# An attention and mixture-of-experts kernel: the first row gather moved into the attention block, and own buffers for the last tile

**Profiler page.** How to read it: one execution, slowest core, us unless ns; L and a number is a source line. 1 busy time by engine, 2 the same in 40 slices (tenths; PEclk the granted TensorE clock), 3 DMA queues, 4 the chain that set the end, 5 groups by cost and what they waited for, 6 DMA issues and landing times.

```text
span 3256.7 us, 46843 instructions
## 1 busy us (share of the span) xinstructions
PE 3115.6 (96%) x15456; PEld 1610.8 (49%) x15457; DVE 1721.5 (53%) x2851; ACT 1289.4 (40%) x1299; POOL 592.3 (18%) x502
## 2 busy tenths in 40 slices
PE   6799999995999999999999999999999999999997
PEld 3455555553454554454554454554444554545553
DVE  3576767764554444555444546454455444554432
ACT  3444434422343343444433434353344433443421
POOL 0022333322111111111111111111111111111111
PEclk8899999997999999999999999999999999999998
DMA  4123222244555555566655656665566655555432
GB/s 150 65 104 111 98 104 98 98 161 138 148 166 139 155 148 155 172 172 168 191 148 155 174 142 195 191 174 155 146 171 168 192 148 155 153 163 143 116 59 58
DMA packets 210440, 468.03 MB, mean 144 GB/s; under 512 B 57762, under 2 KB 57762, under 8 KB 210115
## 3 DMA queue, kind: packets, MB, share of 16 engines
q0 software_dynamic: 45856, 152.33, 20.9%
q10 hardware_dynamic: 94576, 225.46, 20.7%
q1 hardware_dynamic: 69938, 89.38, 8.3%
HBM read 354.64 MB, written 112.46 MB: 143 GB/s over the span
## 4 chain that ended last, share of the span: by engine, by line
PE 74%; DMA 1%; issue 0%; ACT 0%; DVE 0%; SPq 0%; POOL 0%; POOLq 0%
PE psG L1166 23%; PE psU L1166 23%; PE psY L1188 23%; PE psX L1172 4%; PE psA L1179 2%; DMA acc<-y,idxs 0%; DMA idxs<-slots 0%; DMA idxg<-slots 0%; DMA xg<-xn_tab,idxg 0%; DVE y L1113 0%; ACT y L1047 0%; ACT xT L1036 0%; SPq L962 0%; POOL acc L1004 0%; SPq L963 0%
## 5 line engine op out<-in xcount | busy, mean ns | idle before, releaser
L1166 PE MATMUL psG<-W,xT 128*128 128x512 f16 x3456 | 771.4, 380 | 2.8 <-ACT xT L1036 2.8
L1188 PE MATMUL psY<-W,aT 128*128 128x512 f16 x3456 | 769.4, 379 | 1.7 <-ACT aT L1040 1.7
L1166 PE MATMUL psU<-W,xT 128*128 128x512 f16 x3456 | 769.4, 379 | 0.0
L1166 PEld LDWEIGHTS psG<-W,xT 128*128 128x128 f16 x3456 | 338.5, 98 | 412.1 <-issue 4.7
L1188 PEld LDWEIGHTS psY<-W,aT 128*128 128x128 f16 x3456 | 338.0, 98 | 377.3 <-ACT aT L1040 1.9
L1166 PEld LDWEIGHTS psU<-W,xT 128*128 128x128 f16 x3456 | 338.2, 98 | 375.6
L123 DVE SCALAR_TENSOR_TENSOR W<-stage,W 128x2048 f16<-128x2048 f32 x192 | 438.5, 2284 | 3.8 <-ACT W L118 3.8
L1113 DVE SCALAR_TENSOR_TENSOR y<-bias,idxs,y 128x1024 f32<-128x1024 f32 x144 | 184.9, 1284 | 456.2 <-ACT y L1047 456.2
L1004 POOL DMA_INDIRECT acc<-y,idxs x144 | 226.3, 1571 | 986.3 <-DVE y L1113 970.9
L118 ACT ACTIVATE W<-stage 128x2048 f16<-128x2048 f32 x192 | 365.8, 1905 | 48.7 <-issue 38.0
L1047 ACT ACTIVATE y<-psY,idxs 128x1024 f32<-128x1024 f32 x144 | 160.3, 1113 | 515.8 <-DMA idxs<-slots 498.9
(11 more groups left out here) (136 smaller groups left out, 2309.8 us busy)
## 6 DMA issues: line engine op xcount, KB each, us to landing
stage<-in_L_ffn_w_down ACTq DMA_DIRECT2D x62, 1024.0 KB
stage<-in_L_ffn_w_up ACTq DMA_DIRECT2D x61, 1024.0 KB
stage<-in_L_ffn_w_gate ACTq DMA_DIRECT2D x60, 1024.0 KB
stage<-in_x SPq DMA_DIRECT2D x32, 512.0 KB
xr<-in_x SPq DMA_DIRECT2D x32, 512.0 KB
acc<-xr SPq DMA_DIRECT2D x32, 512.0 KB
xn_tab<-x2h SPq DMA_DIRECT2D x32, 512.0 KB
bias<-in_L_ffn_b_down ACTq DMA_DIRECT2D x32, 512.0 KB
```

The source lines that it names most:

```text
L1166: op = pe.matmul(ps[:], xT[:, k, :, a], weights(par, c, offset + k * I, I), start=k == 0 and n == 0, stop=k == KH - 1 and n == 2)
L1188: op = pe.matmul(psY[:, h * HALF:(h + 1) * HALF], aT[:, k, :, a], weights(par, c, 2 * KH * I + k * H + h * HALF, HALF), start=k == 0 and n ...
```

**Old kernel.**

| what | before |
|---|---|
| median of 3 runs | 3249.12 us (3247.87 to 3255.22) |
| the profiled execution's own time | 3258.53 us |
| its span in the trace | 3256.7 us |
| TensorE matmul busy | 3115.6 us (96%) |
| VectorE busy | 1721.5 us (53%) |
| ScalarE busy | 1289.4 us (40%) |
| GpSimd busy | 592.3 us (18%) |
| chain that ended last: TensorE | 74% of the span |
| chain: each of `idxs<-slots`, `acc<-y,idxs` | rounded to 0% |

**Computes.**

```python
x = x + _L0_xattn_ref(_layernorm(x), ctx_1024, Wq, bq, Wk, bk)   # x: (4, 1024, 1024)
x = x + _L0_ffn_ref(_layernorm(x), gate_w, gate_b, w_gate, ...)   # 32 experts, top 4, I = 512

def _L0_ffn_ref(hidden_states, ...):
    logits = x @ gate_w.T + gate_b
    topk_logits, topk_idx = jax.lax.top_k(logits, K)
    topk_weight = jax.nn.softmax(topk_logits, axis=-1)
    ...
    gate = jnp.minimum(jax.lax.ragged_dot(xt, w_gate, group_sizes) + b_gate[gid], 7.0)
    up = jnp.clip(jax.lax.ragged_dot(xt, w_up, group_sizes) + b_up[gid], -7.0, 7.0)
    activated = (up + 1.0) * gate * jax.nn.sigmoid(1.702 * gate)
    outs = jax.lax.ragged_dot(activated, w_down, group_sizes) + b_down[gid]
    ...                                    # y: the weighted sum of a token's 4 rows
```

**Modification.** The buffers `idxg` and `xg` and their semaphores are created outside both blocks. At the end of the attention block SyncE waits for the table rows and the slots to be stored and then loads slots 0 to 127 at their fixed address, and GpSimd starts the first gather there. The experts block no longer does these two. The last tile gets an index buffer `idxs_last` and a row buffer `y_last`. Its index load doesn't wait for the previous tile's rows to be added; its scatter still does.

```diff
 # attention block, SyncE, after the last step
+                sp.wait_ge(s_xnout[t], 16 * (B * NT // 2 + 1))
+            for t in range(2):
+                sp.wait_ge(s_slotout[t], 16 * TOPK * (B * NT // 2))
+            sp.dma_start(g["idxg"][:], slots[0:P, :]).then_inc(g["s_idxg"], 16)
+            for t in range(2):
                 sp.wait_ge(s_x2out[t], 16 * B * NT // 2)
-            for t in range(2):
-                sp.wait_ge(s_xnout[t], 16 * (B * NT // 2 + 1))
 # attention block, GpSimd, after the last step
-            for t in range(2):
-                pool.wait_ge(s_slotout[t], 16 * TOPK * (B * NT // 2))
+            pool.wait_ge(g["s_idxg"], 16)
+            pool.indirect_dma_start(out=g["xg"][:], out_offset=None, in_=xn_tab[:, :],
+                                    in_offset=bass.IndirectOffsetOnAxis(g["idxg"][:, 0:1].bitcast(U32), 0)).then_inc(g["s_xg"], 16)
 # experts block
-            load_slots(sp, idxg, 0, s_idxg)
...
-            alone(sp, s_added, tt, s_past)
-            load_slots(sp, idxs, tt - 1, s_idxs)
+            load_slots(sp, idxs_last, tt - 1, s_idxl)
...
-            gather(0)
...
-            scatter(tt - 1)
+            alone(pool, s_y, tt, s_past)
+            pool.indirect_dma_start(out=acc[:, :], out_offset=bass.IndirectOffsetOnAxis(idxs_last[:, 0:1].bitcast(U32), 0),
+                                    in_=y_last[:], in_offset=None, compute_op=ALU.add).then_inc(s_scat, 16)
...
-            weigh_y(tt - 1)
+            act.wait_ge(s_idxl, 16)
+            act.wait_ge(s_Y, tt)
+            act.activation(y_last[:], psY[:], ACT.Copy, scale=idxs_last[:, 2:3].bitcast(F32)).then_inc(s_y0, 1)
...
-            finish_y(tt - 1, 1)
+            dve.wait_ge(s_y0, tt + 1)
+            dve.scalar_tensor_tensor(out=y_last[:], in0=bias[:, 1, 2 * I:], scalar=idxs_last[:, 1:2].bitcast(F32), in1=y_last[:],
+                                     op0=ALU.mult, op1=ALU.add).then_inc(s_y, 1)
```

More of the change, by code:

```diff
@@ L103, in xattn_moe_kernel @@
         s_wlo = whole.enter_context(nc.semaphore("weights_lo"))
+        idxg = whole.enter_context(nc.sbuf_tensor("idxg", [P, 4], I32))
+        xg = whole.enter_context(nc.sbuf_tensor("xg", [P, 2 * H], F16))
+        s_idxg = whole.enter_context(nc.semaphore("gather_idx_in"))
+        s_xg = whole.enter_context(nc.semaphore("rows_gathered"))
         w_dram = [w.rearrange("e (k p) n -> e p k n", p=P) for w in (w_gate, w_up, w_down)]
@@ L904, in experts @@
         bias = sb("bias", [P, 2, 2 * I + H], F32)
-        idxg = sb("idxg", [P, 4], I32)
+        idxg, xg, s_idxg, s_xg = g["idxg"], g["xg"], g["s_idxg"], g["s_xg"]
         idxs = sb("idxs", [P, 4], I32)
-        xg = sb("xg", [P, 2 * H], F16)
+        idxs_last = sb("idxs_last", [P, 4], I32)
         xT = sb("xT", [P, KH, P, 2], F16)
@@ L915, in experts @@
         y = sb("y", [P, H], F32)
+        y_last = sb("y_last", [P, H], F32)
         xg_w = xg[:, :].bitcast(F32)
@@ L925, in experts @@
         s_bias = sem("bias_in")
-        s_idxg = sem("gather_idx_in")
         s_idxs = sem("scatter_idx_in")
-        s_xg = sem("rows_gathered")
+        s_idxl = sem("last_idx_in")
         s_scat = sem("rows_added")
```

**Estimate beforehand.** The prediction took TensorE to bound the experts block between first and last tile, and counted gains of 3.5 us at the start and 5.1 us at the end: 3249.1 - 8.6 = 3240.5 us, range 3236 to 3245 us.

**Outcome.** The edit hardly moved the run time (-0.29%).

| | before | after |
|---|---|---|
| median of 7 runs | 3255.22 us (3247.87 to 3257.83) | 3243.75 us (3239.61 to 3245.63) |
| ratio of the times | | 0.9971 (95% interval 0.9960 to 0.9983) |
| the profiled execution's own time | 3258.53 us | 3243.75 us |
| its span | 3256.7 us | 3241.9 us |

The change makes the kernel faster by 0.29%, which is 9.4 us of 3255.22 us (5.5 to 13.0 us by the interval). The medians alone are 11.5 us apart and the two profiled spans 14.8 us. The kernel before was at 3249.12 us in the three runs that stand ahead of the prediction; with four more its median is 3255.22 us.

A forecast was written before the change was run, and what follows sets the result against it.

The forecast's parts named there:

- The tail: Behind the last product: weighing starts at 3236.7 us instead of 3241.87, last scatter ready at 3240.0 us, 5.1 us gained.
- near tie: At the last scatter: ready at 3240.0 us, just behind the landing of the previous rows' addition at 3239.34 us.
- The start: Ahead of the first tile: earlier index load and gather shorten TensorE's wait by 3.5 us, between 1.5 and 5.
- About 2 us: Ahead of the first index load: gain, by estimate, from no longer waiting for the block's end and the slot-row read.
- Some 2 us: First index load: ahead of the bias loads it takes nearer 1.57 us than 4.12 us, some 2 us less.
- The bias loads may now run into: First gather: it keeps its 4.09 us, but bias loads may overlap it and cost up to 1 us.
- The other engines start later: Attention block's end: engines start some 4 us later; if later work stretches beyond both gains, about 3256 us; slower: chance 0.03.
- The level: Whole kernel: a time of 3240.5 us, from 3249.1 us less 8.6 us, with a range of 3236 to 3245 us.

**Why the prediction was near in the gain, and off in one step, one term and the level.**

The main cause of the gain is that two waits were shortened, TensorE's ahead of the first tile by 5.0 us (the start seam, from the last slots scatter to the first transposes) and the last scatter's by 5.1 us (the tail seam, from the last down product to the last scatter), and nothing between them moved: from the first transposes to the last down product the two traces differ by 0.06 us of 2430. With the start of the change alone the kernel took 0.9983 of the time before (0.9973 to 0.9993), with the tail alone 0.9982 (0.9971 to 0.9992), with both 0.9971 (0.9960 to 0.9983). By the intervals the two parts add up, though they are too wide to show it closer than some microseconds; the traces do that: the start alone made the start seam 14.9 us and left the tail seam at 13.5 us, the tail alone made the tail seam 9.0 us and left the start seam at 18.8 us, against 19.7 and 13.9 us in the kernel before. By these profiles the start is worth 3.9 to 5.0 us and the tail 4.5 to 5.1 us.

**The tail: right.** The prediction was that the weighing of the last tile's product would start as the product ends, that the last scatter would be ready just behind the landing of the previous rows, and that this gives 5.1 us. The trace has 5.12 us. With the tail alone the landing came last, with the whole change the row buffer did, so the near tie that was forecast is there.

**The start: two causes right but mis-sized, one step wrong.** The gain at the start was put at 3.5 us (1.5 to 5) and measured 5.02 us in the two profiles of before and after, at the top of its range. It had three parts:

- "About 2 us" for leaving the block's end and the slot-row read out of the path of the first index load: 2.96 us. GpSimd's own drain (1.38 us) and the block's hand-over stand ahead of the load, beside the row read of 1.0 us that the prediction took from its rows.
- "Some 2 us" for being ahead of the bias loads: the stretch from load to gather shrank by 3.14 us. The load itself went from 4.12 to 1.6 us, which is 2.5 us and what the two durations named in the prediction (4.12 and 1.57 us) give; "some 2" was rounded down. With the bias loads alone held back in the kernel before, that stretch shrank by 2.52 us, so the cause named was the right one. With the tail alone the load took 3.48 us behind the same bias loads, so the price of being behind them lies between 1.9 and 2.5 us. The last 0.6 us is GpSimd being already at the wait, where it had 0.88 us between the landing and the gather before and 0.3 us after.
- "The bias loads may now run into" the gather, "for up to 1 us", and otherwise the gather keeps its 4.09 us: this step failed. They could not: the bias loads are issued in the experts block, and that opened only after the gather had landed (791.95 us against 790.9 us). A loss of 1.08 us is there all the same, from something that the prediction had not counted. An engine leaves the attention block through a drain, and GpSimd's drain waits for its own gather: 1.38 us where none was under way, 5.17 us with the gather, 9.00 us with a gather slowed by a 2 MB load. So TensorE was released by the block's end and not by the gather, 1.0 us after the rows were there.

**The other engines start later: right, and harmless.** The prediction named this as the way to a slower kernel, and put the delay at some 4 us. Counted from the last slots scatter, the first bias load was issued at 9.63 us before and at 14.66 us after, 5.0 us later. Nothing came of it: VectorE's first use of the bias is behind the first gate product, at 803.10 us, 11 us after the load was issued, and it was released by that product.

**The level: off by a base that was too low, and a range too narrow.** The forecast of 3240.5 us was 3249.12 - 8.6 us. The gain was near (9.4 us by the ratio, 10.1 us in the seams), but 3249.12 us was the median of three runs of a kernel whose seven runs span 3247.87 to 3257.83 us and have their median at 3255.22 us. The measured 3243.75 us lies inside the stated 3236 to 3245 us, near its upper end, and two of the seven runs lie above it. A range of 9 us for the level was narrower than the 10 us over which the kernel before itself spreads. The profiles show where much of that spread arises: the attention block reached its last table at 781.1 us in the kernel before and between 771.1 and 777.7 us in the six other profiles, two of which have the attention code of the kernel before (771.9 and 774.3 us). It also explains the 14.8 us between the two profiled spans: 10.1 us from the change and 4.4 us from an attention block that happened to end earlier. The granted TensorE clock goes with it. Over the stretch from 200 to 500 us it was 0.94 in the two profiles where that table came last (781.1 and 777.7 us), 0.95 where it came at 776.6 us, and 0.97 in the four where it came between 771.1 and 774.3 us. No run changed the clock alone, so it isn't shown to be the cause, nor what sets it.

**What to carry to other kernels.**

When work is moved across a barrier, ask two things: what it no longer stands behind (here a drain, a row read and 1 MB of bias loads, together 6 us in the two profiles), and what now stands behind it (here the barrier itself, which waited for the moved gather and gave 1 us back). Where TensorE bounds a kernel from its first tile to its last, look at the two ends by their own chain of waits: shares of the span show them as 0%, and they held 10 us. And where the forecast gain is smaller than the spread of the runs, forecast it as a difference, and give the level a range as wide as the spread.

**What the runs showed of the hardware that was not expected.**

- GpSimd's drain at the end of a block waits for an indirect load that GpSimd has issued: it ended 0.7 to 0.8 us behind the landing, whether that took 4.2 or 8.0 us. SyncE's drain at the same place took 7 ns, also in the kernel after, where it began at 785.5 us with SyncE's own index load, issued at 784.84 us and landing 1.6 us later, still under way.
- A tiny transfer can land late behind a large one of another queue. The last slots scatter moves 128 slots of 16 bytes, yet landed 7.5 us after its start, while the median one landed after 2.3 us. Part of it is that GpSimd itself was busy with this one for 2.94 us and with most others for 0.96 us. SyncE had issued a 1 MB weight load 2.1 us after the scatter began and 0.8 us before GpSimd was done with it, and that load landed 5.1 us after its issue, at 784.5 us; the scatter's landing followed at 784.8 us. The Trainium skill, page "DMA: Bandwidth & Descriptors", section "Queues, rings and completion order", says that the write which raises a DMA's semaphore lands only after every earlier write of the same DMA engine, across its queues. The order of the two landings agrees with that; no run here took the weight load away, so it isn't shown to be the cause.
- The same size of effect on the first index load was tested: 2 KB took 1.6 us when the 1 MB of bias loads was held back, and 4.12 us (3.48 us in a second profile) when these had been issued up to 0.9 us ahead.
- Moving the first index load and its buffers changed what the slots scatters ahead of it cost GpSimd: 128 of them took 142.6 to 142.8 us in the four kernels with that move, and 169.4 to 170.7 us in the three others, with the same code and shapes. What in the move does it is open, and no time was gained by it that these runs show.
